# Decoder layer with sorted experts on one core: the third batch's routing reordered behind softmax work, scatters between rotations, rows normalised on GpSimd

### What is the reference?

```python
def reference(x, ctx_512, ...):
    # attention: rotary q and k; chunks of 32 keys, each query keeps its own chunk and the best past
    # ones, 4 in all, by q . mean(k); causal softmax; output projection
    x = x + _L0_attn_ref(_layernorm(x), wq, wk, wv, wo)
    # softmax(masked (q k^T / 8) * _layernorm(x)) with q, k from ctx_512
    x = x + _L0_xattn_ref(ctx_512, ctx_512, mask_SxS2_bk1, mask_BxS2_bf0, _layernorm(x), Wq, bq, Wk, bk)
    # ffn: each token to the best of 32 experts
    x = x + _L0_ffn_ref(_layernorm(x), weight, scale, expert_masks, router_w)
    return x

def _L0_ffn_ref(x, weight, scale, expert_masks, router_w):
    probs = softmax(einsum('bsd,ed->bse', x, router_w))
    top1_w, top1_idx = max(probs), argmax(probs)
    w_scaled = clip(round(weight / 0.5), -1, 1) * scale[:, None]
    # token's output: top1_w * (w_scaled * expert_masks[top1_idx]) @ x
```

### What does the change do?

In step 2 of the last pass VectorE does the third batch's cross-attention sums (`post_dve(b - 1, 4)`) behind the step's cosines, and the second norm's statistics (`second_stats`) behind the reciprocals; GpSimd computes the inverse deviation ahead of the step's expert product. In step 3 the normalised rows' transposes, their copy and the logits go through a projection bank, behind the transposes of the probabilities, the exponentials and the weighing. In step 4 the counts come behind the projections, and GpSimd issues three scatters ahead of the queries' rotation and three behind it. Expert columns and 18 of the 37 masks are made in step 6. GpSimd normalises the sorted rows, behind its last expert product; all three pairs are transposed within step 7, in banks of their own. The expert sums lie in banks 0 to 2, the last batch's halves in 4 to 7. Fewer staged tiles are waited for ahead of the last batch's segments, and two products stand behind each of the first twelve experts' segments. Changes of bank numbers alone are left out here.

```diff
-HALVES = (0, 6)
-STAGED_AT = {"bias": 3, "exp": 5, "std": 8, "rows": 12, "counts": 13, "perm": 15}
-MULTIPLIED_AT = {"rows": 8, "logits": 10, "counts": 12, "perm": 13}
+HALVES = (4, 6)
+STAGED_AT = {"product": 2, "x1": 5, "exp": 8, "std": 11, "rows": 16, "counts": 17}
+MULTIPLIED_AT = {"product": 2, "rows": 11, "logits": 14, "counts": 15, "perm": 17}
+EARLY_MASKS = 18
...
-        sums_flat = banks[:, :, :].rearrange("p b n -> p (b n)")[:, 2 * 512:2 * 512 + NA * H]
+        sums_flat = banks[:, :, :].rearrange("p b n -> p (b n)")[:, 0:NA * H]
+        sort_bank = (0, 1, 3)
+        last_bank = (3, 4)
...
+                                    if last and l == AT_COUNTS:
+                                        scatters(0, NA // 2)
                                     rotate(i, r, n_, 2, qt[:, l % 2])
+                                    if last and l == AT_COUNTS:
+                                        scatters(NA // 2, NA)
+                    if last and l == 2:
+                        inverse_std(mv2, rstd2, stats2_ready, 2 * (b - 1) + 2, rstd2_ready, var_eps2_ready)
...
-                    if not first and l in (1, 2 if last else 4):
+                    if not first and l in ((1,) if last else (1, 4)):
...
-                    if last and l in (AT_COUNTS, AT_COUNTS + 1):
-                        pool.wait_ge(tl["places"], 1)
-                        for i in range(NA // 2):
-                            scatter((l - AT_COUNTS) * NA // 2 + i)
...
+            def scatters(i0, i1):
...
+                pool.wait_ge(tl["places"], 1)
+                for i in range(i0, i1):
+                    nc.gpsimd.indirect_dma_start(scratch, bass.IndirectOffsetOnAxis(slot_u[:, i:i + 1], 0),
+                                                 rows[:, i, :], None).then_inc(tl["scattered"], 16)
+            def normalise_pair(m):
+                pool.wait_ge(back[m], 16)
+                for i in (2 * m, 2 * m + 1):
+                    n_ = nc.gpsimd.tensor_scalar(row_pairs[m][:, i % 2, :], xscore[:, i, 0:H], xscore[:, i, 260:261],
+                                                 xscore[:, i, 259:260], ALU.mult, ALU.add)
+                n_.then_inc(tl["normed"], 1)
...
             batches(pool, body)
+            for m in range(NA // 2):
+                normalise_pair(m)
             inverse_std(mv2, rstd2, stats2_ready, 2 * B - 1, rstd2_ready, var_eps2_ready)
             inverse_std(mv2, rstd2, stats2_ready, 2 * B, rstd2_ready, var_eps2_ready)
...
                     if last and l == 2:
                         post_act(b - 1, 3)
-                    if not first and l == (AT_LOGITS if last else 7):
+                    if not first and not last and l == 7:
                         post_act(b - 1, 6)
                     swaps()
+                    if last and l == AT_COLUMNS:
+                        act.wait_ge(tl["expert_columns"], 1)
+                        nc.scalar.activation(expT[:, 0:4 * P], proj[:, 0], ACT.Copy)
+                        nc.scalar.activation(expT[:, 4 * P:NA * P], proj[:, 1, 0:(NA - 4) * P], ACT.Copy).then_inc(tl["expT"], 1)
...
-                    if last and l == 7:
-                        for m in range(2):
-                            normalise_pair(m)
...
+                    if last and l == AT_LOGITS:
+                        post_act(b - 1, 6, proj[:, bank(4, "K"), :])
...
+            sorted_hi(0)
             act.wait_ge(probsT_in_bank, V)
             act.wait_ge(product_in_bank, V - 1)
             nc.scalar.activation(pT[:, :, :], sc[:, 2:4, 0:384], ACT.Copy).then_inc(probsT_ready, 1)
-            normalise_pair(2)
-            sorted_hi(0)
             sorted_hi(1)
+            sorted_hi(2)
             act.wait_ge(product_in_bank, V)
             act.wait_ge(output_added, V - 1)
             copy_ot(oT_hi[:, :, :].rearrange("p k s -> p (k s)"), oT_hi_ready)
-            sorted_hi(2)
...
-                    if last and l == 2:
-                        post_dve(b - 1, 4)
+                    if last and l == AT_LOGITS:
+                        post_dve(b - 1, 5)
+                    if last and l == AT_COLUMNS:
+                        dve.wait_ge(tl["tables"], 1)
+                        sorted_at.extend(load_seg(mybir.EngineType.DVE, 1, E_N, (NA - 1) * P))
+                        sorted_masks(0, EARLY_MASKS)
                     if last and l == 7:
-                        sorted_masks()
+                        sorted_masks(EARLY_MASKS, SEGS)
...
                                     times_cos(use(b, l, name), bank(l, name), 2, qt[:, l % 2])
-                    if not first and l == (AT_LOGITS if last else 7):
+                    if not first and not last and l == 7:
...
                     cosines()
+                    if last and l == 2:
+                        post_dve(b - 1, 4)
                     reciprocals(v, l)
+                    if last and l == 2:
+                        second_stats(b - 1)
                     if not (first and l == 0):
...
-                    if last and l == 2:
-                        post_dve(b - 1, 5)
                     if last and l == AT_LOGITS:
+                        take_logits(b - 1, proj[:, bank(4, "K"), :])
...
                         post_dve(b - 1, 7)
                         one_hot()
                     if last and l == AT_COLUMNS:
-                        dve.wait_ge(tl["tables"], 1)
-                        sorted_at.extend(load_seg(mybir.EngineType.DVE, 1, E_N, (NA - 1) * P))
-                    if last and l == 7:
-                        sorted_lo(0)
-                        sorted_lo(1)
+                        post_dve(LAST, 0)
...
+            def second_stats(p):
+                dve.wait_ge(x2_ready, p + 1)
+                row_stats(pc, rows[:, bass.ds(TT * p, TT), 0:H], bn2, mv2, stats2_ready)
...
-                    dve.wait_ge(x2_ready, p + 1)
-                    row_stats(pc, r2, bn2, mv2, stats2_ready)
+                    if not late:
+                        second_stats(p)
...
+            sorted_lo(0)
+            stages(1)
+            sorted_lo(1)
+            stages(STAGED_AT["product"])
             ot_lo(V - 1)
-            post_dve(LAST, 0)
-            stages(STAGED_AT["bias"])
+            sorted_lo(2)
+            stages(STAGED_AT["x1"])
             post_dve(LAST, 1)
             post_dve(LAST, 2)
             post_dve(LAST, 3)
-            sorted_lo(2)
             stages(STAGED_AT["exp"])
             post_dve(LAST, 4)
+            second_stats(LAST)
             stages(STAGED_AT["std"])
...
-            top_weight(LAST)
-            stages(STAGED_AT["perm"])
             dve.wait_ge(lb["x_in_bank"], 2)
             dve.wait_ge(lb["cleared"], 1)
             copy_last_x(nc.vector.tensor_copy, 1, lb["x_added"])
+            top_weight(LAST)
             nc.vector.tensor_copy(tok_u[:, 0:NA], xscore[:, 0:NA, 258]).then_inc(tl["tokens"], 1)
...
                     if last and l == AT_COUNTS:
-                        sort_counts(v - 1)
-                    if not first and l == (AT_LOGITS if last else 7):
+                        pe.wait_ge(logits_read, b + 1)
+                    if last and l == AT_COLUMNS:
+                        sort_columns()
+                    if not first and not last and l == 7:
                         post_pe(b - 1, 6, v - 1)
                     if l == 6 and not last:
                         pe.wait_ge(xnT_hi_ready, b + 2)
                         pe.wait_ge(xnT_lo_ready, b + 2)
                     projections()
-                    if not first and l == (AT_LOGITS if last else 7):
+                    if last and l == AT_COUNTS:
+                        sort_counts(v - 1)
+                    if not first and not last and l == 7:
                         post_pe(b - 1, 7, v - 1)
...
+                    if last and l == AT_LOGITS:
+                        pe.wait_ge(x2_normed, b)
+                        pe.wait_ge(proj_read_by_act, use(b, 4, "K") - 1)
+                        pe.wait_ge(proj_read_by_dve, dve_seen(use(b, 4, "K"), b, 4, "K"))
+                        transposes(post, proj[:, bank(4, "K"), :]).then_inc(x2T_in_bank, 1)
...
-                        if not first and l == (AT_LOGITS if last else 7):
+                        if not first and not last and l == 7:
...
-                    if last and l == AT_COLUMNS:
-                        sort_columns()
+                    if last and l == AT_LOGITS:
+                        pe.wait_ge(x2T_ready, b)
+                        token_logits(proj[:, bank(4, "K"), :])
                     if last and l == 7:
-                        transpose_sorted(0)
-                        transpose_sorted(1)
+                        for m in range(NA // 2):
+                            transpose_sorted(m)
...
-                if m > 1:
-                    pe.wait_ge(tl["sortedT"], m - 1)
...
             batches(pe, body)
             V = B * STEPS
+            pe.wait_ge(tl["tables"], 1)
```

(61 more changed lines are left out.)

### Where does the old version spend its time?

How to read it: one execution, slowest core, us unless ns; L and a number is a source line. 1 busy time by engine, 2 the same in 40 slices (tenths; PEclk the granted TensorE clock), 3 DMA queues, 4 the chain that set the end, 5 groups by cost and what they waited for, 6 DMA issues and landing times.

```text
span 355.8 us, 7219 instructions
## 1 busy us (share of the span) xinstructions
PE 312.1 (88%) x2191; PEld 270.8 (76%) x2192; DVE 230.6 (65%) x872; ACT 230.3 (65%) x625; POOL 182.2 (51%) x186
## 2 busy tenths in 40 slices
PE   8897999899999899999989999956899866578984
PEld 3576889799888888989978898855798755357873
DVE  4667668755466688576777857685488537877062
ACT  3878999678688969777886989663777681120000
POOL 6556676766368747564775574515448501100032
PEclk9999999999999999999999999996999969699998
DMA  7993051615000000000000000000001400000002
GB/s 248 352 376 73 1 102 20 119 15 106 2 0 3 1 2 1 2 0 0 0 0 0 0 0 0 3 2 0 0 2 48 129 8 2 1 0 2 2 30 89
DMA packets 6061, 15.49 MB, mean 44 GB/s; under 512 B 720, under 2 KB 2960, under 8 KB 6032
## 3 DMA queue, kind: packets, MB, share of 16 engines
q0 software_dynamic: 2000, 6.74, 8.5%
q1 hardware_dynamic: 3728, 7.89, 6.2%
q10 hardware_dynamic: 304, 0.49, 0.5%
HBM read 17.46 MB, written 1.86 MB: 54 GB/s over the span
## 4 chain that ended last, share of the span: by engine, by line
PE 49%; DVE 17%; ACT 14%; issue 10%; POOL 5%; DMA 3%; DVEq 0%; SPq 0%; ACTq 0%; POOLq 0%
PE banks L1103 8%; PE banks L1138 7%; PE banks L1120 5%; PE banks L1149 4%; PE banks L1303 4%; ACT pp L475 4%; PE banks L1109 3%; PE banks L1357 3%; PE banks L1139 3%; PE banks L1129 3%; PE banks L1118 2%; ACT qs L429 2%; DMA experts<-in_wq_dram 2%; ACT oT_hi L422 2%; PE banks L1096 2%
## 5 line engine op out<-in xcount | busy, mean ns | idle before, releaser
L320 POOL TENSOR_TENSOR qs<-qs,tab_sb 128x512 f32<-128x512 f32 (+1 forms) x48 | 53.7, 1119 | 52.9 <-ACT qs L429 52.8
L1138 PE MATMUL banks<-pp,values 128*128 128x256 f32 x128 | 41.5, 407 | 10.6 <-ACT pp L475 9.1
L323 POOL TENSOR_TENSOR qs<-qs 128x512 f32<-128x512 f32 x32 | 41.7, 1302 | 8.5 <-DVE qs L578 4.5
L428 ACT ACTIVATE qs<-banks 64x512 f32<-64x512 f32 (+1 forms) x48 | 25.1, 524 | 31.1 <-PE banks L1103 26.1
L1120 PE MATMUL banks<-kt,qs 128*128 128x264 f32 x128 | 43.1, 418 | 0.0
L372 POOL TENSOR_TENSOR experts<-experts,tern_h 128x512 f16<-128x512 f16 (+1 forms) x32 | 39.9, 1247 | 1.8 <-DVE tern_h L691 1.8
L1149 PE MATMUL banks<-w_hi,oT_hi 128*128 128x256 f32 x128 | 38.9, 304 | 0.8 <-DVE oT_lo L578 0.8
L1149 PE MATMUL banks<-w_lo,oT_hi 128*128 128x256 f32 x128 | 36.1, 282 | 0.0
L1149 PE MATMUL banks<-w_hi,oT_lo 128*128 128x256 f32 x128 | 36.0, 281 | 0.0
L578 DVE TENSOR_TENSOR oT_lo<-banks,oT_hi 128x512 fp32r<-128x512 f32 x32 | 22.1, 692 | 17.5 <-ACT oT_hi L422 17.5
L500 ACT ACTIVATE pp<-pp,small 128x256 f32<-128x256 f32 x64 | 32.0, 500 | 0.0
(11 more groups left out here) (223 smaller groups left out, 876.6 us busy)
## 6 DMA issues: line engine op xcount, KB each, us to landing
experts<-in_masks_dram POOLq DMA_DIRECT2D x8, 512.0 KB, 7.0
experts<-in_wq_dram SPq DMA_DIRECT2D x4, 512.0 KB, 13.5
experts<-in_wo_dram SPq DMA_DIRECT2D x2, 512.0 KB, 13.6
spill<-in_wo_dram SPq DMA_DIRECT2D x2, 512.0 KB, 14.2
xscore<-scratch_rows SPq DMA_DIRECT2D x3, 264.0 KB, 3.1
rows<-in_x_dram SPq DMA_DIRECT2D x1, 768.0 KB, 14.6
experts<-in_wk_dram SPq DMA_DIRECT2D x1, 512.0 KB, 4.3
tab_sb<-in_tables_dram SPq DMA_DIRECT2D x1, 512.0 KB, 8.3
```

Of the source, the lines that this page charges most:

```text
L320: nc.gpsimd.tensor_tensor(sw, sw, (sin_sb if width == 1 else sinq_sb)[:, :].unsqueeze(1).to_broadcast([P, width, S]), ALU.mult).then_inc(s ...
L323: nc.gpsimd.tensor_tensor(dst, dst, sw, ALU.add).then_inc(rotation_done, 1)
L1138: mm(ot[:, h * S:(h + 1) * S], values[:, 0, g * D:(g + 1) * D], pT[:, h, 0:S], start=True, stop=False)
```

### How long did it take before?

| | before |
|---|---|
| time, median of three | 358.63 us |
| the profiled execution's own time | 357.83 us |
| its span in the profile | 355.8 us |
| mean granted TensorE clock | 0.966 of full speed |
| TensorE busy | 312.1 us (88%) |
| VectorE busy | 230.6 us (65%) |
| ScalarE busy | 230.3 us (65%) |
| GpSimd busy | 182.2 us (51%) |

### Did it help?

The kernel now needs 1.0% less time.

The changed kernel takes 355.41 us (median of 10 runs, 353.19 to 357.40) against 359.76 us before (10 runs of the same sessions, 356.88 to 360.83): ratio of the runs 0.9896, 95% interval 0.9864 to 0.9928. The medians differ by 4.35 us, and the ratio, which is not that of the medians, makes 3.7 us of it, where 9 were forecast.

What follows compares the result with a forecast made beforehand. The prediction took waits in program order, not an engine's busy time, to bound the last pass. Gains of 4.5 + 2.2 + 1.3 + 1 = 9 us of 358.6 gave 349.5 us, range 343.5 to 356.

Steps and rivals of the forecast that it cites:

- the sum: Last pass: gains of 4.5, 2.2, 1.3 and 1 us added to 9 us of 358.6.
- First gain: Steps 2 and 3: cosines before cross-attention sums, inverse before expert product; 4.5 of 6.6 us of GpSimd and VectorE waits saved.
- Second gain: Last steps: six scatters in one step and normalising on GpSimd take 4.4 us off ScalarE, half given back; 2.2 us.
- Third gain: Tail: finishing six tiles hidden under TensorE's segments, 1.3 us, and TensorE not waiting for staged tiles, 1 us.
- The other microsecond: Tail: TensorE no longer waits for staged tiles ahead of the last batch's segments, 1 us.
- The danger that the forecast named: Step 4 scatters hold rotations about 4 us each half, GpSimd becomes the chain; only tail gains survive, 360 us; slower 0.05.

### Why the forecast gain came out at less than half

The forecast was right on the side and too large: 9 us against 4.35 between the medians, or 3.7 by the ratio 0.9896. The step that failed is the sum, which added three gains and had no term for the masks that the change puts in front of step 6's reciprocals; two of the three gains were wrong as well. The stated range reached up to 356 us and so held the measured 355.41, without the masks having been weighed.

- **Main cause, unpriced: 18 of the 37 masks stand ahead of step 6's reciprocals.** Before, all 37 lay in step 7, where VectorE had to wait for ScalarE's exponentials anyway (0.94 us of that wait was left behind the masks), and cost nothing there. In the changed kernel ScalarE waits 5.23 us in step 6 for reciprocals behind the masks; the 19 masks left in step 7 hold its reciprocals 0.4 us. With all masks behind step 7's reciprocals the changed kernel took 352.2 us with VectorE's register loads moved too, and 352.4 with the loads left in front (ratio 0.9804 in both, intervals 0.973 to 0.9878 and 0.9751 to 0.9858). So the masks' place takes back 0.92% (0.9896 less 0.9804), or 3.3 us.
- **Why the early masks are so slow.** Five of them take a median 1,186 ns while GpSimd's three expert products run, and 242 ns when the products are held back. The Trainium skill states a mechanism of this kind: "SBUF — State Buffer", section "SBUF: two separate sides", has VectorE's two-port modes and GpSimd share a port pair as a lock for a whole instruction. The trace agrees for products, as the masks' 1,186 ns are about one product's time (3.37 us for three); it does not for GpSimd's normalisation, beside which a mask took 155 ns, and no run shows in which mode the masks ran. Holding the products back until the masks were made did not pay (354.9 us): GpSimd's normalisation came later, and the 19 masks of step 7 took 3.17 us.
- **First gain, 4.5 us for the order of steps 2 and 3: mis-attributed.** The forecast took the waits of VectorE (3.41 us) and GpSimd (3.21 us) as the price and named no other engine. With the order of these two alone changed the kernel took 359.3 us, no less than before (1.0018): TensorE still waited 3.37 us (3.17 before) for the normalised rows ahead of its projections, as they reached it no earlier, 15.8 us after the third batch's statistics for 15.6. With TensorE's transposes and logits moved behind its other work too, and ScalarE's with them, the kernel took 355.7 us (0.9916), 3.0 us less. So the gain needs TensorE's order, which the forecast did not count, and was 3.0 us, not 4.5; what TensorE's order is worth alone was not run.
- **Second gain, 2.2 us for scatters and normalisation: hidden by the masks.** The forecast let six scatters in one step and the normalisation on GpSimd save ScalarE 4.4 us, with half of it given back by the rotations that wait behind scatters. With the orders of all engines but the old scatters and normalisation, step 6's reciprocals come 41.4 us after the third batch's statistics; with the new scatters and the masks behind, 43.2, so 1.8 us are given back by then. Step 7's come at 52.6 and at 49.6 to 50.4, a gain of 2.2 to 3.0 us. (All masks stand ahead of them in the first of these kernels, but VectorE still waits 1.42 us for ScalarE behind them.) How much of it is the normalisation's alone was not run. In the changed kernel, with the masks in front, they come at 56.8, and at 54.9 with one product behind each segment, so nothing of it is left.
- **Third gain, 2.3 us in the tail: not there.** VectorE finished six tiles ahead of the reductions in 5.3 us, and the forecast counted 1.3 us for hiding that behind TensorE, but TensorE's segments ended only 0.9 us before it (at 345.3 us of the span), so little could be hidden. With one product behind each segment put back the time stayed (0.9903 against 0.9896). The other microsecond, staged tiles not waited for, is not to be seen either: from the last batch's x1 to the last reductions it is 47.4 us before, 47.7 in the changed kernel.
- **The danger that the forecast named, scatters that hold the rotations until GpSimd is the chain, stayed small.** Three scatters hold GpSimd for 3.7 us ahead of step 4's query rotation (263.49 to 267.17 us), near the 4 us stated, but TensorE then waits only 0.41 and 0.33 us for rotations. The forecast also read the last scatter of the kernel before as starting at 277.30 us; that is the fifth of six, and the last starts at 278.56. No term of the sum used it.

The measured ratio, divided by the runs: 0.84% from the order on all engines (0.9916), 1.12% more from the rest of the change once the masks are out of the way (0.9804), 0.92% given back by the masks' place (0.9896). The three are differences of measured ratios whose intervals are 0.3 to 0.7% wide to each side; the middle one was not split between scatters and normalisation.

### What carries over to other kernels?

Work that lies free in an engine's wait can become a cost as soon as the wait is removed or the work is moved to a step without one: after taking work off one engine, look again at what its partner does just ahead of the value that it hands over. Price a reorder by the last engine that waits for its result (here TensorE, in program order), and move that engine's instruction behind its independent work. Short VectorE instructions beside GpSimd's elementwise work can take as long as GpSimd's instruction, as the masks did beside the f16 products; put them where nothing waits.

### What was not expected of the hardware?

VectorE's first five masks (128x128, f16) took a median of 1,186 ns beside GpSimd's f16 products and 242 ns with the products held back. Beside its f32 normalisation 13 masks took 2.01 us, where 32 took 3.35 us with GpSimd idle: 155 against 105 ns each, so that work held them far less. 32 register loads on VectorE showed as 2.03 us of issue and cost nothing where VectorE waited anyway. The granted clock of one stretch (249 to 258 us) was 0.81 in the profile of the changed kernel and 1.00 in that of the kernel with one product behind each segment, which is the same up to the tail: 2 us of the last pass that no edit made.
